# The end of an attention and feed-forward kernel: integer search keys, low keys made by VectorE between top-k rounds, and two norms scaled behind their product

## The edit

Three things are done.
- The keys of tile 0's search stay 32-bit integers (z shifted right by 8 bits), which ScalarE reads as they are; the shift is made for each half of z.
- The low keys (high key less the bound, plus the low bits, all in units of 2^-9) are made by VectorE in one pass ahead of round 8 of tile 1's top-k. Before, ScalarE scaled the keys and GpSimd added the low bits.
- In the norms ahead of the first feed-forward block and of W_syn, the rows go to TensorE with the mean taken off only (`centre`), and the inverse deviation multiplies behind the product. The norm ahead of the second attention stays as it was.

The declarations of semaphores are left out.

```diff
@@ -77,6 +77,8 @@
 HALF = ["half 0", "half 1"]
 
 QUARTERS = 4
+LOW_UNIT = 2.0 ** -(LOW_BITS + 1)
+HIGH_ROUND = 8
 LAST = NG - 1
 
 COLS = ["in_blocks", "ln_w", "ln_b", "qln_w", "qxln_w", "kln_w", "kxln_w", "qln_b", "qxln_b", "kln_b", "kxln_b",
...
@@ -239,14 +241,14 @@
         hidT = big[:, 8 * S:16 * S].rearrange("p (a s) -> p a s", a=8)
         z = big[:, 16 * S:16 * S + ST * N].rearrange("p (s n) -> p s n", s=ST)
         zw = xp[:, :, 0:N]
-        keys, low_bits = zw[:, 0, :], pT_self[:].rearrange("p h t s -> p (h t s)")
+        keys, low_bits = zw[:, 0, :].bitcast(I32), pT_self[:].rearrange("p h t s -> p (h t s)")
         keys_below = big[:, 0:N]
         den = sb("den", [P, ST * LH])
         m8 = sb("m8", [P, 8])
 
         bound = sb("bound", [P, 1])
         least_col, less, less_below = sb("least_col", [P, 1]), sb("less", [P, 2, 1]), sb("less_below", [P, 2, 1])
-        base, low_part_bits = sb("base", [P, 1]), sb("low_part_bits", [P, 1])
+        low_part_bits = sb("low_part_bits", [P, 1])
         compared = early[:, 24 * S:24 * S + N // 2].bitcast(BF16)
         yout = xn
 
...
@@ -510,7 +511,7 @@
             pool.memset(root_col[:], 0.5)
             pool.memset(least_col[:], N - 2 * TOPK + 1.0)
             pool.memset(less[:, 0, :], 0.5 - 2.0 ** (HIGH_BITS - 1))
-            pool.memset(less_below[:, 0, :], 0.5 - 2.0 ** (LOW_BITS - 1))
+            pool.memset(less_below[:, 0, :], (0.5 - 2.0 ** (LOW_BITS - 1)) * LOW_UNIT)
             pool.memset(round_cols[:, 0:1], ROUND)
             pool.memset(round_cols[:, 1:2], -ROUND)
             pool.memset(kvbd[:], 0.0)
...
@@ -568,10 +569,6 @@
             for s in range(ST):
                 pool.tensor_tensor(xres[:, 2, s, :], xres[:, 2, s, :], betav, ALU.add)
 
-            pool.wait_ge(low_ready, 1)
-            pool.wait_ge(below_scaled, 1)
-            pool.tensor_tensor(keys_below, keys_below, low_bits, ALU.add)
-            pool.drain().then_inc(below_ready, 1)
             x_rsqrt(1, 2)
             x_rsqrt(0, 1)
 
...
@@ -699,7 +696,7 @@
                 copy(late_raw[:, k % 2, :], bank[:, s * P:s * P + P], cat_scale[:, LAST, h:h + 1])
                 act.drain().then_inc(fq_in, 1)
 
-            def bits(keys_, less_, n_bits):
+            def bits(keys_, less_, n_bits, unit=1.0):
 
                 for n in range(n_bits):
                     act.activation(compared, keys_, ACT.Sign, bias=less_[:, n % 2, :], accum_out=count)
...
@@ -707,7 +704,7 @@
                     act.activation(side, count, ACT.Sign, bias=least_col[:])
                     act.drain()
                     act.activation(less_[:, (n + 1) % 2, :], side, ACT.Identity, bias=less_[:, n % 2, :],
-                                   scale=-2.0 ** (n_bits - 2 - n))
+                                   scale=-2.0 ** (n_bits - 2 - n) * unit)
                     act.drain()
 
             act.dma_start(stage[:].rearrange("p a n -> p (a n)"), w_small[:, 1:3].rearrange("p m k h -> p (m k h)")).then_inc(small_in, 16)
...
@@ -838,14 +835,9 @@
 
             act.wait_ge(keys_ready, 1)
             bits(keys, less, HIGH_BITS)
-            act.activation(base[:], less[:, HIGH_BITS % 2, :], ACT.Copy, scale=2.0 ** (LOW_BITS + 1))
-            act.drain()
-
-            act.wait_ge(rows_ready[1], 3)
-            act.activation(keys_below, keys, ACT.Identity, bias=base[:], scale=2.0 ** (LOW_BITS + 1))
-            act.drain().then_inc(below_scaled, 1)
+            act.sem_inc(high_found, 1)
             act.wait_ge(below_ready, 1)
-            bits(keys_below, less_below, LOW_BITS)
+            bits(keys_below, less_below, LOW_BITS, LOW_UNIT)
             act.sem_inc(bound_ready, 1)
             seen.next(t_full[0])
             seen.next(t_full[1], 3 + 1)
...
@@ -1691,6 +1683,11 @@
                 dve.bn_aggr(mv[:, s, :], bnst[:, s, :])
                 dve.drain().then_inc(xvar_ready, 1)
 
+            def centre(src, s):
+
+                ts(xn[:, s, :], xres[:, src, s, :], mv[:, s, 0:1], ALU.subtract)
+                dve.drain().then_inc(rows_ready[s], 1)
+
             def apply_norm(src, s):
                 dve.wait_ge(xrstd_ready, seen.next(xrstd_ready))
                 ts(xn[:, s, :], xres[:, src, s, :], mv[:, s, 0:1], ALU.subtract, rstd[:, s:s + 1], ALU.mult)
...
@@ -1712,11 +1709,17 @@
                     dve.drain()
                 normed(0, s)
 
-            def residual(dst, src, s):
+            def residual(dst, src, s, deviation=False):
 
                 bank, free = own[s]
+                if deviation:
+                    dve.wait_ge(xrstd_ready, seen.next(xrstd_ready))
                 dve.wait_ge(r_full[s], seen.next(r_full[s]))
-                dve.tensor_tensor(xres[:, dst, s, :], bank[:, 0:H], xres[:, src, s, :], ALU.add).then_inc(free, 1)
+                if deviation:
+                    dve.scalar_tensor_tensor(out=xres[:, dst, s, :], in0=bank[:, 0:H], scalar=rstd[:, s:s + 1], in1=xres[:, src, s, :],
+                                             op0=ALU.mult, op1=ALU.add).then_inc(free, 1)
+                else:
+                    dve.tensor_tensor(xres[:, dst, s, :], bank[:, 0:H], xres[:, src, s, :], ALU.add).then_inc(free, 1)
                 dve.drain()
                 normed(dst, s)
 
...
@@ -1739,11 +1742,21 @@
                 dve.tensor_copy(xT[:, :, P:S], pT[1][:, 0:KC * P].rearrange("p (k s) -> p k s", k=KC)).then_inc(t_free[1], 1)
                 dve.drain().then_inc(xT_ready[1], 1)
 
-            def biased(s):
+            def output_rows(s):
+
+                dve.wait_ge(xrstd_ready, seen.next(xrstd_ready))
+                dve.scalar_tensor_tensor(out=xres[:, 1, s, :], in0=xn[:, s, :], scalar=rstd[:, s:s + 1], in1=b_out_rows[:],
+                                         op0=ALU.mult, op1=ALU.add)
+
+            def biased(s, shifted=None):
                 for c in range(2):
                     half = slice(512 * c, 512 * c + 512)
                     dve.wait_ge(z_full, 2 * s + c + 1)
-                    dve.tensor_tensor(z[:, s, half], pS[:, 2 * s + c, :], b_syn_rows[:, half], ALU.add)
+                    dve.scalar_tensor_tensor(out=z[:, s, half], in0=pS[:, 2 * s + c, :], scalar=rstd[:, s:s + 1], in1=b_syn_rows[:, half],
+                                             op0=ALU.mult, op1=ALU.add)
+                    if shifted is not None:
+                        dve.drain()
+                        ts(shifted[:, half], z[:, s, half].bitcast(I32), LOW_BITS, ALU.arith_shift_right)
                 dve.drain()
 
             def hidden(s, least, parts):
...
@@ -1773,13 +1786,13 @@
             add_projections(0)
             take_turned(STEPS - 2, 0)
             take_turned(STEPS - 2, 1)
-            apply_norm(0, 0)
+            centre(0, 0)
             probabilities(STEPS - 1)
             ternary_steps = straight_through(flat(syn_sb), syn_ready)
             next(ternary_steps)
             dve.wait_ge(late_in, 16 * NLATE)
             add_rows(xres[:, 0], xres[:, 0], ffn_bias_rows, 0)
-            residual(1, 0, 0)
+            residual(1, 0, 0, True)
             take_turned(STEPS - 1, 0)
             take_turned(STEPS - 1, 1)
             apply_norm(1, 0)
...
@@ -1789,20 +1802,17 @@
             quotients(0)
             quantise_tile(3, 1)
             residual(2, 1, 0)
-            apply_norm(2, 0)
+            centre(2, 0)
             add_projections(1)
-            add_rows(xres[:, 1], xn, b_out_rows, 0)
-            apply_norm(0, 1)
+            centre(0, 1)
+            output_rows(0)
             add_rows(xres[:, 0], xres[:, 0], ffn_bias_rows, 1)
 
-            biased(0)
-            ts(zw[:, 0, :].bitcast(I32), z[:, 0, :].bitcast(I32), LOW_BITS, ALU.arith_shift_right)
-            dve.drain()
-            dve.tensor_copy(keys, zw[:, 0, :].bitcast(I32))
-            dve.drain().then_inc(keys_ready, 1)
+            biased(0, keys)
+            dve.sem_inc(keys_ready, 1)
 
             seen.next(t_full[1])
-            residual(1, 0, 1)
+            residual(1, 0, 1, True)
             ts(low_bits.bitcast(I32), z[:, 0, :].bitcast(I32), (1 << LOW_BITS) - 1, ALU.bitwise_and)
             dve.drain()
             apply_norm(1, 1)
...
@@ -1812,8 +1822,8 @@
             for o in range(KC):
                 ts(lqT[:, o, P:S], pS[:, 3, o * P:o * P + P], col["bq"][:, o:o + 1], ALU.add)
                 dve.drain().then_inc(lq_ready[1], 1)
-            dve.tensor_copy(low_bits, low_bits.bitcast(I32))
-            dve.drain().then_inc(low_ready, 1)
+            ts(low_bits, low_bits.bitcast(I32), LOW_UNIT, ALU.mult)
+            dve.drain()
             for o in range(KC):
                 dve.wait_ge(q_full[1], 2 + o)
                 ts(lqf[:, 4 * o:4 * o + 4, P:S], pS[:, 2 + o, :].rearrange("p (a s) -> p a s", a=4), 0.0, ALU.max)
...
@@ -1821,11 +1831,16 @@
             quotients(1)
             x_transposed()
             residual(2, 1, 1)
-            apply_norm(2, 1)
-            add_rows(xres[:, 1], xn, b_out_rows, 1)
```

(13 more changed lines are left out.)

## What the kernel has to compute

```python
x = x + _L0_ffn_ref(_layernorm(x), factors, bias)      # x @ sum(factors) / sqrt(8) + bias
x = x + _L1_xattn_ref(_layernorm(x), ctx, ctx, mask, ...)  # linear attention, 16 heads, relu features
x = x + _L1_ffn_ref(_layernorm(x), ...)

def _L1_ffn_ref(x, W_syn, b_syn, W_out, b_out, gamma, beta):
    z = x_flat @ ternary_quant(W_syn).T + b_syn          # N = 1024
    k = max(1, int(N * (1.0 - 0.9)))                     # 102
    topv, _ = jax.lax.top_k(z, k)
    thresh = topv[:, -1:]
    hidden = jnp.where(z >= thresh, jax.nn.relu(z), 0.0)
    out = hidden @ ternary_quant(W_out).T + b_out
    return layernorm(x + out, gamma, beta)
```

## Baseline

| | before |
|---|---|
| device time, median of 3 runs | 598.17 us (596.4 to 619.61) |
| the profiled execution | 598.4 us, span 596.6 us on its slowest core (core 1) |
| spans of the 8 cores | 590.0 to 596.6 us |
| PE, DVE, ACT, POOL busy | 503.0, 419.2, 399.9, 264.0 us |
| granted TensorE clock, mean of each core | 0.978 to 0.985 |
| chain that ended last, by engine | issue 26%, PE 22%, ACT 18%, DVE 11% |

### Profiler output for the unedited kernel

One profiled execution on the slowest core, in us unless ns is written; L12 is line 12 of the kernel. 1 busy time (PEld: TensorE's weight loads), 2 busy tenths in 40 slices (PEclk: granted clock), 3 DMA queues, 4 the chain that ended last, 5 costly groups with the idle time before them and its releaser, 6 DMA issues.

```text
span 596.6 us, 11465 instructions; the slowest of 8 cores (590.0 to 596.6 us)
## 1 busy us (share of the span) xinstructions
PE 503.0 (84%) x3796; PEld 376.2 (63%) x3796; DVE 419.2 (70%) x1218; ACT 399.9 (67%) x793; POOL 264.0 (44%) x465
## 2 busy tenths in 40 slices
PE   0696968798999999999899999999998879776775
PEld 0344646466787777778678677777876758542233
DVE  1848744597679687777877968776567785556993
ACT  1383646667857857766785784686588854688873
POOL 1100245339646726735864672673586121107011
PEclk9997979999999999999999999999999998999999
DMA  8302003000200200110020010010064000000000
GB/s 191 132 2 106 4 1 108 2 2 0 107 1 2 106 1 2 55 52 2 1 107 2 1 37 1 0 37 2 1 190 170 38 1 2 1 1 2 0 1 18
DMA packets 5754, 22.20 MB, mean 37 GB/s; under 512 B 1216, under 2 KB 2368, under 8 KB 4288
## 3 DMA queue, kind: packets, MB, share of 16 engines
q1 hardware_dynamic: 5168, 20.88, 10.4%
q10 hardware_dynamic: 528, 0.59, 0.7%
HBM read 21.21 MB, written 0.26 MB: 36 GB/s over the span
## 4 chain that ended last, share of the span: by engine, by line
issue 26%; PE 22%; ACT 18%; DVE 11%; POOL 8%; POOLq 6%; DVEq 5%; ACTq 3%; DMA 1%; SPq 0%
PE pS L871 8%; PE pM L871 7%; POOL kx L469 5%; ACT pT_cross L705 4%; ACT xp L645 4%; PE pO L871 4%; DVEq L1403 3%; ACTq L648 3%; DVE bnst_k L1389 2%; ACT stage L611 2%; POOLq L480 2%; POOLq L478 2%; ACT nat L583 2%; DMA ident<-ident_in 1%; DVE w16m L1378 1%
## 5 line engine op out<-in xcount | busy, mean ns | idle before, releaser
L871 PE MATMUL pO<-pT_cross,v 128*128 128x256 f32 (+3 forms) x442 | 93.8, 363 | 0.0
L459 POOL TENSOR_SCALAR nat<-nat,minus_n,rstd_n 128x128 f32<-128x128 f32 x184 | 85.9, 482 | 4.4 <-issue 4.4
L871 PEld LDWEIGHTS pO<-pT_cross,v 128*128 128x128 f32 (+1 forms) x442 | 76.7, 192 | 8.0
L583 ACT ACTIVATE nat<-pM,gsp 128x256 f32<-128x256 f32 x82 | 36.2, 462 | 61.2 <-PE pM L871 59.3
L871 PE MATMUL pS<-kx,qk 128*128 128x512 f16 (+1 forms) x384 | 70.4, 333 | 7.2 <-POOL kx L469 4.7
L975 PE MATMUL pT<-ident,xp 128*128 128x128 f32 (+1 forms) x480 | 65.9, 277 | 2.2 <-ACT pT_cross L583 1.8
L645 ACT ACTIVATE xp<-pS,nmx,expscale 128x1601 f32<-128x1601 f32 x32 | 54.0, 1687 | 13.8 <-DVE nmx L1300 13.7
L871 PEld LDWEIGHTS pS<-kx,qk 128*128 128x128 f16 x384 | 34.7, 98 | 43.6 <-POOL kx L469 6.7
L1402 DVE TENSOR_REDUCE mx<-pS 128x1 f32<-128x1601 f32 x32 | 58.1, 1815 | 4.8 <-PE pS L871 4.7
L871 PE MATMUL pM<-w16m,ctx_space 128*128 128x256 f16 (+1 forms) x456 | 58.0, 277 | 3.5 <-ACT stage L611 1.9
L975 PEld LDWEIGHTS pT<-ident,xp 128*128 128x128 f32 (+1 forms) x480 | 55.6, 143 | 4.6 <-issue 2.6
(11 more groups left out here) (298 smaller groups left out, 1089.0 us busy)
## 6 DMA issues: line engine op xcount, KB each, us to landing
wraw<-wg SPq DMA_DIRECT2D x8, 1024.0 KB, 6.2
wraw<-wp SPq DMA_DIRECT2D x8, 512.0 KB, 6.9
nat<-factors SPq DMA_DIRECT2D x1, 2048.0 KB, 9.0
nat<-ctx_t SPq DMA_DIRECT2D x2, 800.5 KB, 12.4
w16m<-wsyn SPq DMA_DIRECT2D x1, 1024.0 KB, 6.8
w16m<-wout SPq DMA_DIRECT2D x1, 1024.0 KB, 9.9
stage<-w_small ACTq DMA_DIRECT2D x1, 512.0 KB, 9.2
wraw<-w_small SPq DMA_DIRECT2D x2, 256.0 KB, 11.1
```

The costliest lines, as they stand in the source:

```text
L459: i = pool.tensor_scalar(rows_[:, r, :], rows_[:, r, :], minus_n[:, r:r + 1], rstd_n[:, r:r + 1], ALU.add, ALU.mult)
L583: return act.activation(o, i, ACT.Copy, scale=scale)
L871: i = pe.matmul(o, a, b, start=first and n == 0, stop=last and n == len(pairs) - 1, skip_group_check=lax)
```

## A guess before measuring

Bound: ScalarE's search for tile 0's threshold, with VectorE's top-k beside it and TensorE's last products behind. Of 4 us off the search TensorE passes 1.8: 598.2 - 1.8 = 596.4, taken as 596.2 us, range 593.3 to 598.8.

## Measured

The edit hardly moved the run time (+0.5%).

The kernel after takes 601.63 us (median of 15 runs, 598.5 to 655.37), the one before 598.28 us (median of 15). In a few executions of either kernel one die runs at a lower granted clock and takes longer (613.27 and 655.37 us after), and ratios here leave those out. The ratio is 1.005, 95% interval 1.0034 to 1.0066: slower by 3 us, where 2 us faster was forecast. The profiled execution took 601.76 us, with a span of 599.9 us on core 4. The cores' spans are 595.4 to 599.9 us (590.0 to 596.6 before), their mean granted clocks 0.970 to 0.974 (0.978 to 0.985 before).

What follows compares the result with a forecast made beforehand.

Steps and rivals of the forecast that it cites:

- the last norm's wait for the deviation, 1.30 us: Tile 1's last norm: only the added bias row still waits, ahead of the transposed copy, leaving about 0.5 us gained.
- VectorE reaches round 8 at 565.1, about when the high bits come: Tile 1's top-k on VectorE, 1.1 us earlier than 566.16; high bits at 564.8, so it hardly waits.
- forecast 4: End of ScalarE's search for tile 0's threshold: 1.2 + 2.9 = 4 us earlier.
- The search starts 1.2 us earlier, and tile 1's chain 0.6 us: Search start: float-key cast (0.69 us) and one deviation wait go, shift split; tile 1's chain starts 0.6 us earlier.
- the slower side that the prediction named: ScalarE reading integer keys 0.2 us slower in each of 23 rounds: about 600.5 us; over 2% slower given 3%.
- One VectorE pass in place of the scaling and the addition, 1.4 us: Between high bits and low rounds: the gap falls from 4.3 us to about 1.4 us.
- The 2.06 us of idle time on TensorE ahead of tile 0 as the gain: TensorE's last products: tile 1's product ends near 584.8, tile 0 turned at 586.6 before, so 1.8 us gets through.
- the forecast 2 us: Whole kernel: 598.2 - 1.8 = 596.4, taken as 596.2 us since the front of the end may give 0.2 us more.

## Looking back

### Why the prediction was wrong

The main cause of the slowdown is a stall that the scaled norms bring. GpSimd makes the inverse deviation and behind it, once the rows of tile 1 are ready, runs its pass on W_out (128x1024, about 2.4 us). Before, the rows were ready only behind the deviation, and VectorE's pass on the output rows began 0.04 us ahead of GpSimd's and took 0.43 us. With the mean alone taken off, the rows are ready before the deviation is. So GpSimd goes straight from the deviation to W_out, and VectorE, which still needs the deviation for the output rows, began 0.07 us behind it and took 2.56 us. The copy that feeds the product for z stands behind that pass, TensorE idled 2.87 us with its transposes done, and then ran the first half of that product at 1.2 GHz, 5.07 us for 3.67. From tile 1's last residual sum to the first maxima all cores took 11.6 to 13.0 us instead of 8.7. With GpSimd held back until the output rows were written, and nothing else changed, the pass took 0.48 us and the kernel 598.45 us (ratio to before 0.9992) instead of 601.6. With the scaled norms as the only change the kernel took 600.57 us, with the integer keys and VectorE's low keys as the only change 598.2 us.

VectorE's pass ended 0.2 us behind GpSimd's first (542.22; that one, half of 4.84 us from 539.59, at 542.0). With VectorE's pass 0.65 us ahead of GpSimd's it took 0.48 us. That a lead of 0.04 us would be enough for it was seen only with the kernel before's pass on these rows, a plain addition. The Trainium skill, "SBUF — State Buffer", section "Who interferes with whom", says that a VectorE instruction with two SBUF inputs contends with a GpSimd instruction that reads SBUF. The Trainium skill, "SBUF — State Buffer", section "SBUF: two separate sides", says that the one that starts first gets the shared pair of ports for the whole instruction. An estimate by that rule, with the durations of this trace: VectorE's pass is longer by what is left of GpSimd's first, 2.42 - 0.07 = 2.3 us. The trace nearly agrees, with 2.56 us against 0.48, or 2.1 us more.

Point by point:
- Of the last norm's wait for the deviation, 1.30 us, the prediction took "about 0.5 us" as gained: this step failed. The mean's removal was indeed freed of the wait (0.35 us, right behind the statistics), and the order rows first, copy second was seen. But the prediction priced the rows at their usual length and did not ask what else the earlier rows set off. From tile 1's last residual sum the copy came 1.5 us later instead of 0.5 us earlier, and the half clock behind it cost 1.4 us more. Without the stall the term is about 0.3 us: with the scaled norms alone and GpSimd held back, the first maxima came 8.34 to 8.36 us behind the last residual sum, against 8.64 to 8.69 before.
- "VectorE reaches round 8 at 565.1, about when the high bits come": the high bits came at 564.91 (forecast 564.8), VectorE at 570.39, 5.3 us late. Of this 3.5 us is the first miss, and 1.7 us is tile 1's stretch between its residual sums, 15.69 us on this core against 13.98 on the core that was read, at 1.2 GHz in part. The lateness cost nothing by itself: with the low keys made ahead of round 6, ScalarE's wait on the slowest core fell from 6.83 to 1.40 us, and its search ended 4.1 us earlier than before, counted from tile 0's last residual sum (69.7 us against 73.8; forecast 4), and yet the kernel took 601.6 us.
- The search starts 1.2 us earlier, and tile 1's chain 0.6 us: right. From tile 0's last residual sum to the first Sign it is 8.94 us instead of 10.07 on every core, 1.1 us less, and to tile 1's first residual sum 9.55 instead of 10.13. Integer keys cost ScalarE nothing: 1.15 us a Sign both ways, so the slower side that the prediction named did not occur.
- One VectorE pass in place of the scaling and the addition, 1.4 us: it took 1.28 us, and with its drain tile 1's chain from first maxima to product is 1.39 us longer. Right.
- The 2.06 us of idle time on TensorE ahead of tile 0 as the gain, less what tile 1's chain loses: right on the core that was read, but taken for the whole kernel. That core, 1, is one of three whose search ended last. The five others were already bound by tile 1's chain, at 1.2 GHz in part between its residual sums (16.8 to 17.1 us apart, 14.0 on the three). They have nothing to gain from a shorter search and pay for the pass: with GpSimd held back, core 0 takes 76.6 us from tile 1's first residual sum to the end, against 75.6 before. A core that keeps its clock there gains what was forecast. In a kernel with GpSimd held back and one more unread matmul in tile 1's chain (ratio to before 0.9965, 0.9931 to 0.9998), core 0 takes 83.2 us from tile 0's last residual sum to the end, against 84.9 on core 1 before: 1.7 us. In the profile of the change and in that with GpSimd held back no core kept its clock all through that stretch, so the forecast 2 us did not come even without the stall.
- Why these cores lose the clock stays open. That the change makes more cores lose it is a hint, from one profile each: three of eight kept it before, and none with the change, with GpSimd held back, or with either half alone. But the scaled norms alone with GpSimd held back, which is the same program up to there as without the hold, had three again. In the profile before, the cores that kept it have a mean granted clock of 0.983 or more, the others 0.978. In the runs that the ratios count, 108 of 248 cores of the kernel before have 0.982 or more, none of 72 with the new keys alone, and 2 of 64 with the whole change and GpSimd held back. A mean over the span does not say where a core lost it.

### What to carry to other kernels

Making one step ready sooner also releases everything else that waits for the same signal: before counting a removed wait, list what that semaphore starts on the other engines, and whether it would now begin ahead of an instruction on the path. If it would, give the other engine a signal behind the critical instruction; here that one wait was worth 3 us. And read a late stage on all cores: where some end on one chain and some on the other, shortening the one that the slowest core shows moves the end only as far as the other chain lets it.

### What was not expected of the hardware

- A VectorE pass of two SBUF inputs (128x256, float32) took 2.56 us when it began 0.07 us behind a GpSimd pass, and 0.48 us alone; a like pass (an addition) that began 0.04 us ahead took 0.43 us. Two of VectorE's passes that read PSUM kept their length during the same GpSimd work (0.75 us for the halves of z, whose second input is in SBUF, and 0.41 us for the copy).
- TensorE's granted clock was 1.00 at 539.5, and 0.50 from 543 to 545 after an idle stretch of 2.87 us: the product took 5.07 us (up to 6.74 us on another core with the norms alone) instead of 3.67. Behind 2.25 us of idle time ahead of tile 0's last products it was 0.50 too on one core (scaled norms alone, GpSimd held back), and behind 2.06 us at the same place before it was 1.00.
- One program, one execution: the same stretch of tile 1's chain takes 14.0 us on some cores and 16.8 us on others. VectorE's instructions there take the same on both; the granted clock and with it TensorE's durations differ (2.08 us against 1.13 for one product). In the kernel before, the cores with 14.0 us had taken 1.4 to 1.5 us longer between tile 0's last two residual sums.
